# Attention loop of an audio tower kernel: idle matmuls taken out, scores, slots and transposed scores in another order, last batch reordered

## The edit

The table `BUSY` goes, and with it every `keep_warm` inside `to_stack`, `score`, `values` and `values_t`, ahead of the loop's `score_t(i - 1, 0)` and at the end of an iteration (its entries of 0 made none). The loop takes its pieces in another order on PE, ACT, DVE and POOL; the copies of the experts' bias move from iteration 0 to 1 on DVE. After the loop, the gate of chunk 0 and experts 0 and 1 come earlier among the pieces of the last batches, experts 2, 3 and 4 each one place earlier, and 10 `keep_warm` matmuls are left of 24. Five of the six transposed scores of the last two batches change banks, with their waits.

```diff
...
 WIDE = 256
 GROUPS = ((0, 1), (1, B))
 WARM = (8, 5, 8, 3, 8, 11, 6, 8, 8, 4)
-BUSY = {"slots": 1, "stack": 0, "maxima": 2, "masked": 0, "values": 1, "row": 3}
 PREPARED = 10
...
         def score_t_bank(b, k):
-            return {(B - 2, 1): TR, (B - 1, 0): S, (B - 1, 2): S}.get((b, k), P)
+            return S if (b, k) in ((B - 2, 2), (B - 1, 1)) else P
         DOWN = (6, 7)
         OUT = ((M0, 0), (M0, 0), (M1, 256), (M1, 256))
...
             pool.tensor_copy(be2_two[:, 0:2 * EXPERTS].rearrange("p (a e) -> p a e", a=2),
                              be2.rearrange("p (a e) -> p a e", a=1).to_broadcast([D, 2, EXPERTS])).then_inc(s_be2, 1)
             for i in range(1, B):
+                if i >= 2:
+                    causal(i - 2, (2,))
                 if i + 1 < B:
                     rotate(i + 1)
-                if i >= 2:
-                    causal(i - 2, (2,))
                 causal(i - 1, (0, 1))
+            gate_power(0)
             causal(B - 2, (2,))
-            gate_power(0)
             causal(B - 1, (0, 1, 2))
             gate_power(1)
...
                     values_out(i - 2)
                 if i == 0:
                     act.activation(pick[0:2 * EXPERTS, :, :], pick_raw[:, :, :], ACT.Identity).then_inc(s_picked, 1)
-                move_stack(i + 1, 0)
                 if i >= 1:
                     exp(i - 1, 0)
                     exp(i - 1, 1)
-                move_stack(i + 1, 1)
+                move_stack(i + 1, 0)
                 if i >= 1:
                     exp(i - 1, 2)
+                    exp(i - 1, 3)
+                move_stack(i + 1, 1)
+                max_out(i)
                 if i >= 2:
                     feat_out(i - 2)
-                if i >= 1:
-                    exp(i - 1, 3)
-                max_out(i)
                 if i >= 1:
                     exp(i - 1, 4)
                     exp(i - 1, 5)
...
             values_out(z - 2)
             exp(z - 1, 0)
             exp(z - 1, 1)
+            feat_out(z - 2)
             exp(z - 1, 2)
+            max_out(z)
             exp(z - 1, 3)
-            max_out(z)
+            gate_square(0)
             exp(z - 1, 4)
             exp(z - 1, 5)
-            feat_out(z - 2)
-            values_out(z - 1)
-            gate_square(0)
             exp(z, 0)
             exp(z, 1)
             exp(z, 2)
+            gate_high(0)
             exp(z, 3)
+            values_out(z - 1)
+            exp(z, 4)
+            gate_relu(0)
+            exp(z, 5)
             feat_out(z - 1)
-            exp(z, 4)
-            exp(z, 5)
-            gate_high(0)
-            gate_relu(0)
-            values_out(z)
             router_exp(0)
             act.activation(warm[:, 0:1], cell[0:TILE, 0:1], ACT.Gelu)
...
                                    bias=be1[:, 2 * e + half:2 * e + half + 1]).then_inc(s_gelu, 1)
             gelu(0)
+            values_out(z)
             router_tanh(0)
             gelu(1)
             gelu(2)
+            combine_out(0)
             feat_out(z)
-            combine_out(0)
             gelu(3)
             gelu(4)
             gelu(5)
...
                 slots_low(i + 1)
                 neg_maximum(i, 2)
                 neg_maximum(i, 3)
-                move_stack(i + 1, 0)
-                if i >= 2:
-                    normalise(i - 2)
-                neg_maximum(i, 4)
-                move_stack(i + 1, 1)
-                neg_maximum(i, 5)
-                if i >= 2:
-                    residual(i - 2)
-                if i == 0:
+                if i == 1:
                     dve.wait_ge(s_fold, 5)
                     V.tensor_copy(be2_hi[:, :], bank(M0, D, D, 304)).then_inc(s_be2, 1)
                     dve.wait_ge(s_be2, 2)
...
                         .then_inc(s_be2, 1)
                     V.tensor_copy(o_bias[:, :], bank(M0, D, 1, 300)).then_inc(s_fold_lo, 1)
                     dve.wait_ge(s_fold_lo, 8)
+                move_stack(i + 1, 0)
+                neg_maximum(i, 4)
+                neg_maximum(i, 5)
+                if i >= 2:
+                    normalise(i - 2)
+                move_stack(i + 1, 1)
+                if i >= 2:
+                    residual(i - 2)
             z = B - 1
-            for u in range(6):
+            neg_maximum(z, 0)
+            neg_maximum(z, 1)
+            neg_maximum(z, 2)
+            normalise(z - 2)
+            for u in range(3, 6):
                 neg_maximum(z, u)
-            normalise(z - 2)
             residual(z - 2)
             gate_var(0)
-            normalise(z - 1)
             gate_rstd(0)
             gate_norm(0)
+            gate_low(0)
+            normalise(z - 1)
+            router(0, range(R_EXP))
             residual(z - 1)
-            gate_low(0)
-            router(0, range(R_EXP))
             def weigh(n):
...
                     V.tensor_tensor(total[c][:, cols], bank(DOWN[c], D, CH)[:, cols], chunk(h, c)[:, cols], ALU.add)\
                         .then_inc(s_total, 1)
-            router(0, range(R_EXP, R_DIFF))
+            router(0, range(R_EXP, R_END))
             normalise(z)
-            router(0, range(R_DIFF, R_END))
             weigh(0)
             residual(z)
             weigh(1)
...
                 if b >= 1:
                     pe.wait_ge(s_tr_act, 2 * b + k)
-                    keep_warm(BUSY["slots"], TR)
                 pe.wait_ge(s_slot_hi, 3 * b + 3)
                 pe.wait_ge(s_slot_lo, 2 * b + 2)
                 pe.wait_ge(s_v, b + 1)
...
                 st, at = stack[b % 3], score_bank(b, k)
                 if k == 0:
                     wait(pe, s_mt_out, b)
-                    if b >= 1:
-                        keep_warm(BUSY["stack"], S)
-                    else:
+                    if b == 0:
                         pe.wait_ge(s_blank, 5)
                     pe.wait_ge(s_tr_act, 2 * b + 2)
                     pe.wait_ge(s_tr_dve, 2 * b + 2)
...
                 st, at = stack[b % 3], score_t_bank(b, k)
                 if k == 0:
                     pe.wait_ge(s_v, 2)
-                if at == TR:
-                    pe.wait_ge(s_max, 6 * B - 2)
-                elif (b, k) == (B - 1, 0):
+                if (b, k) == (B - 2, 2):
                     pe.wait_ge(s_mt_out, B)
                 else:
-                    wait(pe, s_exp, {(B - 2, 2): 6 * b + 2, (B - 1, 1): 6 * b, (B - 1, 2): 6 * b + 2}
+                    wait(pe, s_exp, {(B - 1, 0): 6 * b - 2, (B - 1, 1): 6 * b, (B - 1, 2): 6 * b + 2}
                          .get((b, k), 6 * b + 2 * k))
                 keep_warm(warm_up, at)
                 if k == 0:
...
                 wait(pe, s_o_out if b and OUT[b - 1][0] == M1 else s_resid, b)
                 if b == 0:
                     pe.wait_ge(s_fold_lo, 8)
-                keep_warm(BUSY["masked"], M0)
                 pe.wait_ge(s_masked, 3 * b + 3)
                 pe.wait_ge(s_v, b + 1)
                 o = bank(M0, D, 2 * T).rearrange("p (g t) -> p g t", g=2)
...
             def values_t(b):
                 wait(pe, s_resid if b and OUT[b - 1][0] == M1 else s_nt_out, b)
-                keep_warm(BUSY["values"], M1)
                 pe.wait_ge(s_o_out, b + 1)
                 for t in range(2):
                     for g in range(2):
...
                 pe.wait_ge(s_resid, 2 * c + 2)
                 if c == 0:
-                    pe.wait_ge(s_exp, 6 * (B - 2) + 4)
+                    pe.wait_ge(s_max, 6 * B - 2)
                 for j in range(CT):
                     t = slice(c * CH + j * TILE, c * CH + (j + 1) * TILE)
                     last = mm(bank(G[c], TILE, D, j * D), h[:, t], centre, start=True, stop=True)
...
             def up(n):
                 c, e = divmod(n, EXPERTS)
                 if n < 2:
-                    pe.wait_ge(s_exp, 6 * B - 2 * n)
+                    pe.wait_ge(s_exp, 6 * B - 2 + 2 * n)
                     pe.wait_ge(s_wsplit, 2 * W_PIECES)
                 for half in range(2):
                     wait(pe, s_gelu, 2 * (n - 2) + half + 1)
...
                     values(i - 2)
                 else:
                     keep_warm(WARM[3 + 5 * i], M1)
+                if i >= 1:
+                    score_t(i - 1, 0)
                 score(i, 1)
                 to_stack(i + 1, 0)
                 if i >= 1:
-                    score_t(i - 1, 0, BUSY["maxima"])
+                    score_t(i - 1, 1)
                 else:
                     keep_warm(WARM[3], M1)
+                score(i, 2)
                 if i >= 2:
                     values_t(i - 2)
-                score(i, 2)
                 to_stack(i + 1, 1)
                 if i >= 1:
-                    score_t(i - 1, 1)
+                    score_t(i - 1, 2)
+                max_t(i)
                 if i >= 2:
                     normed_t(i - 2)
                 if i + 2 < B:
                     project(i + 2)
-                max_t(i)
-                if i >= 1:
```

(46 more changed lines are left out.)

## What the kernel has to compute

```python
h = batchnorm(relu(frames @ W + b))                 # 5 frames of context, 252 tokens a row, D = 128
# attention, 8 heads, per batch row
cq, ckv = layernorm(x @ W_dq), layernorm(x @ W_dkv) # x = layernorm(h)
q, k, v = [cq @ W_uq, rope(cq @ W_qr)], [ckv @ W_uk, rope(x @ W_kr)], ckv @ W_uv
p = softmax(where(causal, q @ k.T * scale, -inf))
h = h + (p @ v) @ W_o.T
# mixture of experts on every token: 8 experts, hidden 256, the two largest gates
gate = softmax(relu(y @ gw1 + gb1) @ gw2 + gb2)     # y = layernorm(h)
w = softmax(top_2(gate))
h = h + sum_e w[e] * (gelu(y @ we1[e] + be1[e]) @ we2[e] + be2[e])
```

## Baseline

| | |
|---|---|
| time, median of 3 | 175.94 us |
| profiled execution, its own time | 174.76 us |
| span of the profiled (slowest) core | 172.8 us |
| PE busy | 155.4 us (90%), 835 instructions |
| DVE, ACT, POOL busy | 94.4, 77.9, 37.2 us |
| chain that ended last, by engine | PE 80%, DVE 8%, DMA 5%, ACT 3% |
| of it PE L1007 (`keep_warm`) | 11% |

### One profiled run, no edit

One profiled execution on the slowest core, in us unless ns is written; L12 is line 12 of the kernel. 1 busy time (PEld: TensorE's weight loads), 2 busy tenths in 40 slices (PEclk: granted clock), 3 DMA queues, 4 the chain that ended last, 5 costly groups with the idle time before them and its releaser, 6 DMA issues.

```text
span 172.0 us, 2348 instructions; the slowest of 8 cores (169.4 to 172.8 us)
## 1 busy us (share of the span) xinstructions
PE 155.4 (90%) x835; PEld 95.5 (56%) x835; DVE 94.4 (55%) x232; ACT 77.9 (45%) x136; POOL 37.2 (22%) x84
## 2 busy tenths in 40 slices
PE   6669999989979879998997988969999999999992
PEld 1124447457737647576563644848766656665540
DVE  4034778456897496676461261563563792236551
ACT  3125864316363036736345463877456834443000
POOL 8171005808154012502305161000200000000000
PEclk9956999699999999999999999999999999999999
DMA  5999994000000000000000000000000000001001
GB/s 137 233 257 253 226 327 167 0 4 4 0 2 0 5 1 0 2 4 0 2 4 2 0 0 4 0 2 0 0 0 4 0 0 0 0 0 60 0 0 60
DMA packets 2483, 7.56 MB, mean 44 GB/s; under 512 B 437, under 2 KB 1473, under 8 KB 2217
## 3 DMA queue, kind: packets, MB, share of 16 engines
q1 hardware_dynamic: 2185, 6.86, 14.4%
q10 hardware_dynamic: 288, 0.57, 1.3%
HBM read 6.88 MB, written 0.52 MB: 43 GB/s over the span
## 4 chain that ended last, share of the span: by engine, by line
PE 80%; DVE 8%; DMA 5%; ACT 3%; issue 2%; SPq 0%; DVEq 0%; ACTq 0%
PE ps L1247 16%; PE ps L1007 11%; PE ps L1018 9%; PE ps L982 7%; PE ps L984 6%; PE ps L983 6%; DMA frames<-in_frames_dram 5%; PE ps L1060 4%; PE ps L1149 2%; PE ps L1230 2%; PE ps L1095 2%; PE ps L1098 2%; PE ps L1124 2%; PE ps L1174 1%; DVE neg_max L760 1%
## 5 line engine op out<-in xcount | busy, mean ns | idle before, releaser
L1007 PE MATMUL ps<-idle 128*128 128x512 bf16 x107 | 31.3, 412 | 1.3 <-DVE idle L634 1.3
L941 DVE TENSOR_TENSOR act_f<-act_f,ps 128x1008 f32<-128x1008 f32 x16 | 19.2, 1203 | 19.8 <-PE ps L1230 17.5
L1247 PE MATMUL ps<-act_f,w 128*128 128x504 f32 x64 | 29.5, 586 | 0.0
L592 ACT ACTIVATE act_f<-ps,ffn_pack 128x504 f32<-128x504 f32 x32 | 20.8, 682 | 16.1 <-PE ps L984 15.9
L1018 PE MATMUL ps<-frames,conv_in 120*128 120x504 f32 x32 | 17.8, 710 | 3.5 <-DMA frames<-in_frames_dram 3.2
L760 DVE TENSOR_REDUCE neg_max<-ps 126x2 f32<-126x504 f32 (+1 forms) x24 | 15.4, 676 | 4.6 <-PE ps L1098 2.8
L1247 PEld LDWEIGHTS ps<-act_f,w 128*128 128x128 f32 x64 | 11.9, 189 | 9.9 <-issue 8.9
L1007 PEld LDWEIGHTS ps<-idle 128*128 128x128 bf16 x107 | 10.3, 105 | 11.6 <-issue 3.9
L982 PE MATMUL ps<-xh,w_hi 128*128 128x504 f32 x32 | 16.2, 507 | 0.0
L487 ACT ACTIVATE p<-ps 126x504 f32<-126x504 f32 x24 | 13.0, 588 | 5.6 <-PE ps L1121 3.8
L1018 PEld LDWEIGHTS ps<-frames,conv_in 120*128 120x128 f32 x32 | 7.0, 231 | 13.7 <-DMA frames<-in_frames_dram 6.6
(11 more groups left out here) (219 smaller groups left out, 235.6 us busy)
## 6 DMA issues: line engine op xcount, KB each, us to landing
frames<-in_frames_dram SPq DMA_DIRECT2D x4, 708.8 KB, 15.0
w_raw<-in_we_dram SPq DMA_DIRECT2D x1, 1024.0 KB, 18.7
w<-in_we_dram SPq DMA_DIRECT2D x1, 1024.0 KB, 20.5
pack<-in_pack_dram ACTq DMA_DIRECT2D x1, 493.0 KB, 7.1
frames<-in_frames_dram SPq DMA_DIRECT2D x2, 236.2 KB, 4.7
frames<-in_frames_dram SPq DMA_DIRECT2D x1, 472.5 KB, 8.6
out_dram<-total SPq DMA_DIRECT2D x1, 252.0 KB, 2.1
out_dram<-total SPq DMA_DIRECT2D x2, 126.0 KB, 1.8
```

The source lines that it names most:

```text
L592: act.activation(act_f[p][:, half, :], bank(UP + 2 * (n % 2) + half, D, CH), ACT.Gelu, bias=be1[:, 2 * e + half:2 * e + half + 1]).then_in ...
L941: V.tensor_tensor(act_f[p][:, :, :], act_f[p][:, :, :], share, ALU.mult).then_inc(s_weighed, 1)
L1007: mm(bank(k, 128, 512), idle[:, 0:128], idle[:, :], start=True, stop=True)
L1247: last = mm(bank(DOWN[c], D, CH), w2[:, cols], act_f[n % ACTS][:, half, :], start=False, stop=e == EXPERTS - 1 and half == 1)
```

## Forecast, written ahead of the run

The prediction took TensorE to bound the kernel where the change acts. Its terms, 4.3 us in the loop plus 3.7 and 3 after it minus 3 given back, sum to 8.0 us: 167.9 us, range 164.5 to 171.5.

## Timing with the edit

Faster: a run takes 5.7% less time than it did.

The changed kernel takes 168.13 us in the median of 4 runs (164.75 to 169.96), against 175.99 us for the kernel before in the same comparison. The ratio is 0.943, 95% interval 0.936 to 0.949. On a second chip it took 169.56 us against 175.48 us, ratio 0.965 (0.957 to 0.972). The ratios, unlike the medians, leave out slow executions, here those of 169.43 and 169.96 us, so 0.943 rests on the other two, 164.75 and 166.83 us; the medians alone would give 0.955.

What follows compares the result with a forecast made beforehand.

Steps and rivals of the forecast that it cites:

- TensorE sets the pace, and the idle matmuls stand on its chain: Attention loop to the end: TensorE bounds the kernel; 37 idle matmuls go at 0.215 us each, 8.0 us.
- All of the loop's 4.3 us come off: In the loop: 20 idle matmuls at 0.215 us go, 4.3 us, with little new waiting expected from the new order.
- the sum: Whole kernel: 4.3 in the loop + 3.7 and 3 after it - 3 given back is 8.0 us.
- After the loop, 3.7 us of idle matmuls and 3 us of idling won, 3 us given back: Last batch and first gate, 31.2 us: 17 idle matmuls (3.7 us) and about 3 us idling won, 3 us lost.
- The router's wait: From the end of values_t, 112.57 to 115.67 us: TensorE waits 3.1 us for the router; expert 3 moves into it.
- the 3.1 us: After the loop, 112.57 to 115.67 us: claimed as TensorE's wait for the router.
- The give-back: After the loop: masked probabilities queue behind the gate's power on GpSimd, values_out behind exponentials on ScalarE; 3 us lost.
- The experts only shift: Experts after 116 us: bound by TensorE, they only move earlier, with no gain or loss of their own.
- The clock stays at 1.00: TensorE's granted clock, 1.00 in these stretches before: the 8.0 us sum includes no loss from a fall.
- the way to slower: Without fillers TensorE idles enough for its clock to fall to half; slower by over 0.2% has chance 0.06.
- the likeliest case: Whole kernel: 8.0 us come off, giving 167.9 us; faster by over 0.2% has chance 0.92.
- a long fall: TensorE's clock at half for some 24 us of work: adds 12 us and ends at about 178.8 us.

## Afterwards

### Why the prediction was right in its total and wrong in its parts

The main cause of the outcome: the change shortens the work between the first score and the last matmul by 10.7 us on every core that keeps its clock (120.5 to 109.8 us), half by the new order and half by fewer idle matmuls, and then loses 3 to 5 us of it because TensorE's clock falls to half in iterations 0 and 1 on some cores, of which the slowest sets the time. Measured: 168.1 us on the first chip; on a second 169.6 us, and 165.1 us there with five idle matmuls put back in iteration 0; on a third 164.4 us with a single one of 0.2 us put back, where no core lost its clock in the loop and the kernel was 11.1 us faster than the one before.

- **TensorE sets the pace, and the idle matmuls stand on its chain.** Right, but only in part. 37 of them at 0.215 us are 8.0 us; taking out the 37 alone shortened the way from the first score to the last matmul by 5.4 us on undisturbed cores, and putting them back in the new order lengthened it by 5.1 us. Most of the rest had filled waits: TensorE's idle time rises by 1.8 and 1.9 us when they go.
- **All of the loop's 4.3 us come off, since the new order adds little waiting.** The mechanism was right in part, and the size wrong twice. The three iterations went from 35.3 to 29.9 us at full clock, 5.4 us. Idle matmuls alone gave 3.2 of that (35.3 to 32.1 us in the old order), not 4.3; the new order gave the other 2.2 us, for which the sum had no term: it took the order for something that merely keeps the waits small. In fact it removes some: in the loop TensorE waited 2.8 us for the maxima before and 1.6 us after.
- **After the loop, 3.7 us of idle matmuls and 3 us of idling won, 3 us given back: 3.7 us.** Measured 5.2 us, from the first score of the last batch to the end (85.2 to 79.9 us). Of that 3.2 us is the order's (85.2 to 82.0 us with all idle matmuls in place). The router's wait went, as foreseen, because an expert's matmuls moved into it, but the prediction misread its size: the 3.1 us were the length of the chain on VectorE, during which TensorE was still busy with an expert, and its own wait was 1.5 us. The give-back came on the two engines that were named: TensorE waits 1.2 us for masks behind the gate's power on GpSimd, as said, and 1.3 us for `values_out` on ScalarE, 2.5 us of the 3 assumed. There it is less the exponentials than a step of the gate that stands in the way: ScalarE idles 2.6 us for that step's input, with `values_out` queued behind it. In all, 3.5 us of old waits gave way to 2.8 us of new ones, where the sum had 3 us against 3.
- **The experts only shift.** Right: their part is shorter by 1.3 us only because the first matmuls of one more expert are now done ahead of the router's result.
- **The clock stays at 1.00.** This is the step that failed. The fall was named as the way to slower, with a price of 0.5 us for each us at the half level, but the likeliest case gave it none. The price was near, if the time is counted as spent: 13.7 us at the half level cost a core 5.6 us, and 6.8 us cost another 2.4. (The time named for a long fall is mis-added: 12 us on top of the forecast 167.9 are 179.9 and not 178.8.) It came in both profiled executions of the changed kernel, on four and on five of eight cores, and lasted up to 13.7 us on a core (its iterations 0 and 1 took 13.3 and 12.6 us, not 10.2 and 10.0). In the time it cost 4.4 us on one chip, 169.6 us as changed against 165.1 us with five idle matmuls back, which themselves take 0.6 us; on another chip the single one that stands ahead of the fall gave 164.4 us and the other four 170.0 us. A kernel in the old order with the same 37 out took 175.4 us, no better than before: there the clock cost all that was won.
- The total, 8.0 us forecast and 7.9 us measured, held by luck: a gain 2.7 us larger than the sum met a loss of about that size that the sum left out. On a second chip the loss was larger, and only 5.9 us of the gain were left.

The Trainium skill, "TensorE: Matmul & The Clock Gate", section "A second HAM failure mode: psum-queue depth-cycling", says of another kernel that very short idle times between groups of matmuls came often enough to make the clock swing between its levels. The trace agrees in so far as no long idle time stood ahead of the fall: from the first score on, the longest of TensorE's was 1.16 us, and the clock went to 0.50. But it was one gap and not many, and the kernel before has the same gap (1.15 us) and keeps its clock, so no run here shows that this is the cause.

### What to carry to other kernels

Price idle matmuls in two ways before taking them out: how many fill a wait anyway (here 2.6 to 2.9 of 8.0 us came to nothing), and which ones hold the clock. Take them out a few at a time, and look at the clock of every core, not of one. Here a single one ahead of the place of the fall held it and cost nothing (164.4 us), while four behind that place, without it, did not (170.0 us on the same chip). And try the order by itself: giving TensorE other work while the maxima are taken and while the router computes took about 4 us of its waiting away, of a gain of 5.3 to 5.6 us, with the fillers in or out.

### What the runs showed of the hardware

- In one execution of one program, cores part ways: the same instructions, within 0.1 us of each other from the first score up to that point, kept 1.00 on four cores and fell to 0.50 on four. In another execution it was five, and not the same ones.
- What TensorE did in the stretch ahead of the fall does not tell these cores apart. In the 5 us from the first score, at a granted clock of 1.00, it was busy 3.73 to 3.82 us on the four that fell right behind them and 3.76 to 3.82 us on the four that did not; with one more idle matmul in that stretch none of the eight fell. Why it is just this place, and how the clock would do with yet other spacing, these runs don't show.
- In the first execution the half clock lasted into the eight idle matmuls of iteration 1 on cores 0, 3 and 4, to 68.5, 65.5 and 67.5 us, and on core 7 it ended with iteration 0, at 61.5 us. Every core that fell came back to 1.00.
